# Graph attention over two layers: plain block products in the first unit of each layer, weight sums behind them

**Trace summary.** The page is one execution under the profiler, slowest core; times in us unless marked ns, Lnnn a source line. Parts: engine busy times, 40 slices in busy tenths (PEclk is TensorE's granted clock), DMA queues, the critical chain, the costliest instruction groups (busy, mean ns, idle before and its releaser), DMA issues.

```text
span 2402.9 us, 53382 instructions
## 1 busy us (share of the span) xinstructions
PE 2286.0 (95%) x21568; PEld 1812.0 (75%) x21568; DVE 1768.3 (74%) x3296; ACT 930.8 (39%) x1737; POOL 1018.1 (42%) x1056
## 2 busy tenths in 40 slices
PE   3699999999999999999778999999999999999996
PEld 2577778887777888777656887777788777778874
DVE  6587777777777777777766777777777777777776
ACT  4443434334333443433443433343433343333331
POOL 5644344344344434443654434433443443443320
PEclk9799999999999999999889999999999999999998
DMA  8234444443444344344434554445455544554531
GB/s 223 54 84 98 91 106 93 103 103 79 94 100 106 91 104 105 77 97 112 119 106 119 115 129 117 119 104 130 113 121 126 116 123 105 123 118 126 126 80 60
DMA packets 471190, 259.09 MB, mean 108 GB/s; under 512 B 416416, under 2 KB 420512, under 8 KB 470944
## 3 DMA queue, kind: packets, MB, share of 16 engines
q1 hardware_dynamic: 470944, 255.68, 44.5%
HBM read 104.60 MB, written 50.33 MB: 64 GB/s over the span
## 4 chain that ended last, share of the span: by engine, by line
PE 84%; DVE 6%; POOL 4%; issue 2%; DMA 2%; ACT 1%; SPq 1%; DVEq 0%; ACTq 0%; POOLq 0%
PE ps_a L1349 9%; PE ps_a L1353 9%; PE ps_a L1351 9%; PE ps_a L1363 5%; PE ps_a L1365 5%; PE ps_a L1367 5%; PE ps_b L1353 5%; PE ps_b L1349 5%; PE ps_b L1351 5%; PE ps_d L1353 2%; PE ps_d L1349 2%; PE ps_d L1351 2%; PE ps_b L1365 2%; PE ps_b L1363 2%; PE ps_b L1367 2%
## 5 line engine op out<-in xcount | busy, mean ns | idle before, releaser
L546 POOL TENSOR_TENSOR ring<-xr,ring 128x384 f16<-128x384 f32 x496 | 504.0, 1031 | 661.4 <-ACT ring L713 661.4
L1349 PE MATMUL ps_a<-hop,w_hi 128*128 128x256 f16 x2304 | 634.9, 276 | 46.7 <-DVE w_lo L916 32.0
L1351 PE MATMUL ps_a<-hop,w_hi 128*128 128x256 f16 x2304 | 634.6, 275 | 0.0
L1353 PE MATMUL ps_a<-hop,w_lo 128*128 128x256 f16 x2304 | 634.2, 275 | 0.0
L983 DVE TENSOR_TENSOR m_lo<-stage,m_hi 128x512 f16<-128x512 f32 x288 | 227.6, 790 | 142.0 <-ACT m_hi L754 141.8
L754 ACT ACTIVATE m_hi<-stage 128x512 f16<-128x512 f32 x288 | 180.4, 626 | 386.6 <-DVE stage L974 222.0
L1349 PE MATMUL ps_b<-hop,w_hi 128*128 128x256 f16 x1152 | 315.6, 274 | 6.7 <-DVE stage L968 6.7
L1351 PE MATMUL ps_b<-hop,w_hi 128*128 128x256 f16 x1152 | 315.4, 274 | 0.0
L1353 PE MATMUL ps_b<-hop,w_lo 128*128 128x256 f16 x1152 | 315.3, 274 | 0.0
L1349 PEld LDWEIGHTS ps_a<-hop,w_hi 128*128 128x128 f16 x2304 | 227.7, 99 | 88.0 <-issue 24.0
L713 ACT ACTIVATE ring<-xr 128x384 f16<-128x384 f32 x498 | 251.7, 511 | 73.5 <-DMA hop<-ring 58.3
(11 more groups left out here) (196 smaller groups left out, 5131.3 us busy)
## 6 DMA issues: line engine op xcount, KB each, us to landing
h_rows<-z SPq DMA_DIRECT2D x64, 384.0 KB, 3.3
xr<-h_rows SPq DMA_DIRECT2D x64, 384.0 KB, 3.8
xr<-x_rows SPq DMA_DIRECT2D x62, 384.0 KB, 4.1
res<-x_rows SPq DMA_DIRECT2D x62, 384.0 KB, 4.0
out<-z SPq DMA_DIRECT2D x62, 384.0 KB, 3.0
mask<-adj_rows SPq DMA_DIRECT2D x32, 256.0 KB, 2.7
hop<-ring SPq DMA_TRANSPOSE x499, 2.8
res<-w_chunks SPq DMA_DIRECT2D x12, 384.0 KB, 5.3
```

Source lines behind the costliest of these rows:

```text
L546: nc.gpsimd.tensor_tensor(to[:, 1, :], piece_at(pair_rows(r), i), to[:, 0, :], ALU.subtract).then_inc(s_lo, 1)
L1349: nc.tensor.matmul(to, w_hi[:, w, k, at], h[:, k, :], start=(fresh and oo == 0 and k == 0), stop=False, skip_group_check=True)
L1351: nc.tensor.matmul(to, w_hi[:, w, k, at], h[:, HK + k, :], start=False, stop=False, skip_group_check=True)
L1353: ins = nc.tensor.matmul(to, w_lo[:, w, k, at], h[:, k, :], start=False, stop=(k == HK - 1), skip_group_check=True)
```

**Timings so far.**

| | before |
|---|---|
| time, median of 3 (lowest, highest) | 2405.92 us (2404.8, 2406.25) |
| profiled execution: its time, its span | 2404.6 us, 2402.9 us |
| TensorE busy | 2286.0 us (95%) |
| VectorE busy | 1768.3 us (74%) |
| GpSimd busy | 1018.1 us (42%) |
| ScalarE busy | 930.8 us (39%) |
| chain that ended last | TensorE 84%, VectorE 6%, GpSimd 4%, issue 2%, DMA 2% |

**Task.**

```python
h = relu(layernorm(x))                       # x: 128 graphs x 64 nodes x 768
for l in range(2):
    m_left, m_right = h @ W_left[l].T, h @ W_right[l].T
    u_left  = einsum('bih,bjh->bij', h, m_left)  / sqrt(768)
    u_right = einsum('bih,bjh->bij', h, m_right) / sqrt(768)
    u = u_left * triu(adj, k=0) + u_right * swapaxes(triu(adj, k=1), 1, 2)
    e = exp(u) * adj
    attention = e / (e.sum(2, keepdims=True) + 1e-10)
    ctx = attention @ (h @ W_lin[l].T + b_lin[l])
    h = relu(layer_norm(ctx, ln_a[l], ln_b[l]))  # std with ddof=1, eps on std
out = x + h
```

**Modification.** In units 0 and 16 TensorE forms each block of a job from two plain block products (eight in place of seven), with a new fifth split of each weight chunk, B12, kept in buffers that are idle then. ScalarE and VectorE read a plain block straight from PSUM, without the combining steps. The sums are formed after the splits of the plain blocks: for the chunks 0 to 8 and 15 to 17 by VectorE, for 9 to 14 by GpSimd. Chunks 0 to 8 all get a landing buffer of their own. The rows of unit 0 (and of unit 16) are no longer summed into S1 to S4, which the seven products need. The second layer's chunks 9 to 11 are split in unit 15, the rest in unit 16.

```diff
+BLOCKS = {11: ((A11, 0), (A12, 1)), 22: ((A21, None), (A22, 6)), 12: ((A11, None), (A12, 6)),
+          21: ((A21, 0), (A22, 1))}
...
-        W_SLOT = (0, 1, 2, 3, 4, 5, 6, 0, 1) + (0, 1, 2, 0, 0, 5, 6, 0, 1)
+        W_SLOT = (3, 4, 5, 6, 1, 2, 7, 8, 9) + (0, 8, 0, 8, 0, 8, 0, 8, 1)
...
+        def blocks_of(chunks):
+            return [(c, step) for step in (0, 1, B12) for c in chunks]
+        def sums_of(chunks):
+            return [(c, step) for c in chunks for step in (2, 3)]
+        EXCHANGE = {16: blocks_of((9,)), 18: blocks_of((10,)), 20: sums_of((9,)), 22: sums_of((10,)),
+                    33: blocks_of((11,))}
+        V_BLOCKS = [(c, step) for c in (17, 15, 16) for step in (0, 1)]
+        V_B12 = [(c, B12) for c in (17, 15, 16)]
+        W_ORDER = (blocks_of((0, 1)) + blocks_of((2, 3)) + sums_of((0, 1)) + sums_of((2, 3)) + blocks_of((4, 5))
+                   + blocks_of((6, 7, 8)) + sums_of((4, 5)) + sums_of((6,)) + sums_of((7,)) + sums_of((8,)))
...
             def load_chunk(c):
                 if W_BEFORE[c] >= 0:
                     sp.wait_ge(s_w_lo, w_count(W_BEFORE[c], 3))
...
             def m_high(n, par, i, c):
...
+                if is_plain(n):
+                    act.wait_ge(s_p[BLOCK_COUNTS[c][1]], 5 * n + i + 1)
+                    nc.scalar.activation(m_at(m_hi, c), m_part(block_bank(par, i, c)), ACT.Copy, scale=INV
+                                         ).then_inc(s_m_hi, 1)
+                    return
...
+            def own_weight_sums(c):                     # VectorE
+                r, done = raw[W_SLOT[c]], 4 * OWN_SUMS.index(c)
+                b11, b21, b12, b22 = r[:, 0, 0:HK, :], r[:, 0, HK:K, :], r[:, 1, 0:HK, :], r[:, 1, HK:K, :]
+                dve.wait_ge(s_w_lo, w_count(c, B12))
+                nc.vector.tensor_tensor(b11, b12, b11, ALU.subtract).then_inc(s_wt_first, 1)
+                dve.wait_ge(s_wt_first, done + 1)
+                nc.vector.tensor_tensor(b12, b22, b12, ALU.subtract).then_inc(s_wt_first, 1)
+                dve.wait_ge(s_wt_first, done + 2)
+                nc.vector.tensor_tensor(b22, b22, b11, ALU.subtract).then_inc(s_wt_first, 1)
+                dve.wait_ge(s_wt_first, done + 3)
+                nc.vector.tensor_tensor(b21, b21, b22, ALU.subtract).then_inc(s_wt_first, 1)
...
+            def first_unit(n, par, r):                  # VectorE, unit 0
+                for step in (0, 1, B12):
+                    lo(2, step)
+                    lo(3, step)
+                m_low(n, par, 0, 11)
+                own_weight_sums(0)
+                x_stats(r, 0)
+                x_stats(r, 1)
+                m_low(n, par, 0, 22)
+                x_shift(r, 0)
+                own_weight_sums(1)
+                x_shift(r, 1)
+                weight_lo(0, 1)
+                m_low(n, par, 0, 12)
+                weight_lo(1, 1)
+                own_weight_sums(2)
+                own_weight_sums(3)
+                m_low(n, par, 0, 21)
+                weight_lo(2, 1)
+                weight_lo(3, 1)
+                m_low(n, par, 1, 11)
+                for step in (0, 1, B12):
+                    lo(4, step)
+                    lo(5, step)
+                m_low(n, par, 1, 22)
+                for step in (0, 1, B12):
+                    for c in (6, 7, 8):
+                        lo(c, step)
+                m_low(n, par, 1, 12)
...
+            def second_unit(n, par, r):                 # VectorE, unit 16
...
+                m_low(n, par, 1, 22)
+                blocks_lo(13)
+                m_low(n, par, 1, 12)
+                blocks_lo(14)
+                c_stats(n - 1, 3)
+                c_center(n - 1, 3)
+                c_affine(n - 1, 3)
+                m_low(n, par, 1, 21)
+                weight_lo(13, 1)
+                m_low(n, par, 2, 11)
+                weight_lo(14, 1)
+                for c, step in V_BLOCKS:
+                    lo(c, step)
+                m_low(n, par, 2, 22)
+                for c, step in V_B12:
+                    lo(c, step)
+                own_weight_sums(17)
+                m_low(n, par, 2, 12)
+                weight_lo(17, 1)
+                m_low(n, par, 2, 21)
+                own_weight_sums(15)
...
+            def m_block(n, par, i, c):                  # TensorE
+                pe.wait_ge(s_w_lo, split_of(n, i, c))
...
+                for second, (o, w) in enumerate(BLOCKS[c]):
...
+                    for oo in range(2):
...
+                        for k in range(HK):
...
+                            nc.tensor.matmul(to, high, h[:, k, :], start=(second == 0 and oo == 0 and k == 0),
+                                             stop=False, skip_group_check=True)
+                            nc.tensor.matmul(to, high, h[:, HK + k, :], start=False, stop=False,
+                                             skip_group_check=True)
+                            ins = nc.tensor.matmul(to, low, h[:, k, :], start=False, stop=(k == HK - 1),
+                                                   skip_group_check=True)
...
+            def plain_unit(n, par):                     # TensorE
+                m_block(n, par, 0, 11)
...
+                m_block(n, par, 0, 22)
+                next_context(n, 0)
+                m_block(n, par, 0, 12)
+                next_context(n, 1)
+                m_block(n, par, 0, 21)
+                m_block(n, par, 1, 11)
+                next_context(n, 2)
+                m_block(n, par, 1, 22)
+                scores(n, par, 0)
+                m_block(n, par, 1, 12)
+                next_context(n, 3)
+                m_block(n, par, 1, 21)
+                m_block(n, par, 2, 11)
+                m_block(n, par, 2, 22)
+                scores(n, par, 1)
+                m_block(n, par, 2, 12)
+                m_block(n, par, 2, 21)
...
```

**Predicted.** Weight preparation, not TensorE's own work, was taken to bound the kernel where the change acts. 66 us won back less 17 us of added products gave 49 us less: 2357 us, range 2331 to 2386 us.

**After the run.** The edit saved 1.1% of the run time.

The changed kernel takes 2378.69 us (median of 4 runs, 2374.55 to 2380.22) beside 2405.36 us (2404.33 to 2406.25) for the kernel before: a ratio of 0.9887, 95% interval 0.9869 to 0.9904. The profiled execution, the slowest of the four, took 2380.22 us, with a span of 2378.5 us; beside the profiled execution of the kernel before it is 24.4 us shorter. The prediction of 2357 us had the direction and held the time in its range, but 27 us were won of 49.

What follows compares the result with a forecast made beforehand.

Steps and rivals of the forecast that it cites:

- this chain: Plain units: split, four GpSimd sums (1.24 us and more each) and split again no longer stand before the second product.
- 56 us as lost between 20 and 160 us: Start: TensorE's 782 matmuls are 84 us of work in 140, at the rate between 200 and 360 us.
- a wait of 32.0 us on weight splits: Start: TensorE's wait on a VectorE weight split, read as saying what the lost time waits on.
- 66 of the 103 us lost would come back: 36 of 56 us at the start and 30 of 47 us at the change of layer return.
- m_lo would stand behind the sums in VectorE's queue: Plain units: some waits remain because m_lo, the split, stands behind VectorE's new sums; no separate size given.
- chunks would be loaded late: Second plain unit: some waits remain as two chunks load only when earlier ones are through; no separate size.
- The price of the eighth product: Plain units: one more product per block job costs TensorE 8.7 us a unit, 17 us in all.
- The way to the slower side: VectorE's new operations stand before m_lo, 79 us exposed, giving about 2416 us; chance of slower by over 0.2%: 0.04.
- 62 new VectorE operations at 1.27 us each: Two plain units: 44 sums and 18 more splits on VectorE, all at the rate while GpSimd works, 79 us.

**Why the prediction was right in direction and half as large as forecast.**

**Main cause of the gain: the weight sums no longer stand between the plain splits and the second product.** The change took 27 us off, 2378.7 us beside 2405.4. With nothing but the arithmetic of GpSimd's four sums a chunk cut, the kernel before took 2363.1 us beside 2407.5: the sums held it by 44 us, in the units in which weights are prepared (20.5 us in unit 0, 11.1 in unit 15, 10.2 in unit 16). The change forms the sums behind the products that can do without them. Behind its first matmul TensorE waits 1.0 us on the splits of the left and right weights in place of 10.6, units 0 and 1 together become 14.3 us shorter and units 15 to 17 together 15.5. The prediction named this chain, and here it was right. A part of the gain at the start has another cause: the first matmul starts after 16.2 us in place of 21.4, and with the sums cut from the kernel before it still started after 20.8.

Two things stay open. How much of the 44 us came from the sums' place ahead of the second split, and how much from VectorE's being slower beside them, is not shown; up to the first attention step VectorE's instructions took 12.8 us less without the sums. And the change also drops combining steps and the row sums of units 0 and 16; what these gave was not tried alone.

**One reading was wrong, though the cause that it pointed to was right.** The prediction counted 56 us as lost between 20 and 160 us and named for it a wait of 32.0 us on weight splits. Of these, 21.4 us were the wait for the first matmul, nearly all of it ahead of that stretch and hardly any of it behind sums (without them it was 20.8). TensorE stood idle 42 us in the stretch: 12.0 us on weight splits, 8.4 on m_lo (the low part of a product's result, that VectorE forms for the scores), 7.5 on blocks that VectorE combines, 6.5 on one that ScalarE handles, 6.1 on value splits and 1.8 on DMA. Its other waits there, of the kernel before:

```profile
PE ps_s L1464 <- DVE m_lo L983: 8.4, 3, 5.9
PE ps_b L1349 <- DVE stage L968: 6.7, 1, 6.7
PE ps_a L1349 <- ACT stage L737: 6.5, 1, 6.5
PE ps_a L1363 <- DVE wv_lo L916: 6.1, 2, 4.2
```

**The step that failed: that 66 of the 103 us lost would come back.** The forecast was 66 us back (36 at the start, 30 at the change of layer) less 17 us of added products, 49 us; 27 us came. Since the added products show as 3.7 us only, about 30 us came back in place of 66. The prediction did say that m_lo would stand behind the sums in VectorE's queue and that chunks would be loaded late; it put too small a price on both. The runs and the trace name what took the rest; each was tried alone, so the numbers need not add up:

- A queue order in unit 0 cost 10.6 us. VectorE stood still from 30.95 to 42.8 us on a one-column shift, which needs a power from GpSimd, which stood behind the triangle mask, which waited for rows loaded behind five weight chunks. With only the power put ahead of the mask the kernel took 2367.1 us beside 2407.5, and unit 0's first attention step came at 112.5 us in place of 123.1. The prediction did not see this wait, though the chain of the kernel before has the same order:

```profile
48.71 6.10 DMA mask<-adj_rows
54.88 1.26 POOL mask L574
56.14 0.52 POOL x_scale L540
56.68 0.17 DVE x_bias L956
```

- VectorE's own sums cost 10.2 us in unit 0 and 4.2 us in unit 16. With their arithmetic cut the changed kernel took 2359.7 us beside 2407.5. The work moved from one queue that TensorE waited for into another.
- GpSimd's sums of chunks 9 to 14 cost 8.6 us in unit 16: there a chunk can land only when the sums of the chunk two before it are split, and TensorE stands 7.0 us for the last ones. With these sums cut the changed kernel took 2361.6 us beside 2402.4. Putting the mask behind the first two of them, where GpSimd idled 26 us, gave 1.7 us, so idle time of GpSimd was not the limit.
- Unit 1's 6.5 us are read from the trace and were not tried. Chunk 8's sums and splits stand there in VectorE's program until 165.4 us; two transposes into the buffer that this chunk held wait for them, the next rows' load stands behind those in the DMA queue (168.1 us), VectorE waits 6.5 us for the rows, and TensorE 4.9 us for VectorE. Of the changed kernel, the DMA queue and VectorE:

```profile
168.11 1.05 SPq L433 DMA_DIRECT2D xr<-x_rows  x2
```

```profile
171.92 1.02 DVE L1143 BATCH_NORM_STATS2 x_bn<-xr 128x6 f32<-128x384 f32 x2 [6.50 <-DMA xr<-x_rows]
```

**The price of the eighth product was over-sized: 17 us were counted, 3.7 show.** The count of TensorE's work was sound, but it was taken as if TensorE paced the plain units. With one product less in every job of them the kernel took 2375.0 us beside 2407.5, against 2378.7 beside 2405.4, a difference that is not clear of noise; in the traces the last attention step came at 2343.7 in place of 2347.4 us, units 0 and 16 were 0.9 us shorter each, and TensorE's waits on m_lo in the first 165 us rose from 17.5 to 21.1 us. This error has the other sign and hid part of the first: with the products at 3.7 us and the rest as it was, the forecast would have been about 2344 us, some 35 us off in place of 22. That the two errors offset each other is luck.

**The way to the slower side did not come.** The prediction had all of 62 new VectorE operations at 1.27 us each, exposed. They are 66 (48 sums, not 44, and 18 splits), and most sums took 0.56 us; those that met GpSimd took up to 1.24.

**What to carry to other kernels.**

When work is moved off the chain that the slow engine waits for, ask whose queue it enters and what stands behind it there: the sums left GpSimd and stood in front of the low parts in VectorE's. A one-column operation that needs another engine's result is a wait like any other; before placing it, follow that engine's program back to the DMA it may be held by, and see what was issued ahead of that transfer. Price added matmuls only if the busy engine is the pacing one in that stage; a run with that work left out tells it in one number.

**What the runs showed of the hardware.**

TensorE's granted clock was lower in the kernel that left TensorE less work. From 20 to 125 us the changed kernel's TensorE was busy 85.3 us at 0.90; with one product less it was busy 76.8 us at 0.87, with the powers ahead of the mask 91.5 us at 0.97 (1.00 is its upper level, 2.4 GHz, and a mean below 1 holds time at the lower one, 1.2 GHz). So a run with work left out is not the same run minus that work: here TensorE's busy time fell by 8.5 us in the stretch, and unit 0 became only 0.9 us shorter. There is one profile of each kernel. These are the lines of the three: the changed one, the one with a product less, the one with the powers first (columns as in the stretches above).

```profile
20.00:125.00 105.00, 85.30 (x762) 68.03 (x762) 83.38 (x131) 46.07 (x82) 33.64 (x30) 0.90 0.43 116
```

```profile
20.00:125.00 105.00, 76.77 (x686) 60.84 (x687) 83.83 (x132) 45.68 (x81) 33.66 (x30) 0.87 0.42 116
```

```profile
20.00:125.00 105.00, 91.53 (x828) 73.09 (x829) 93.63 (x157) 48.64 (x86) 36.19 (x33) 0.97 0.43 117
```

VectorE takes longer while GpSimd works. The same split of 384 columns took VectorE 1.27 us at 68.30 us, while GpSimd formed two low parts (66.73 to 69.15 us), and 0.54 us right behind:

```profile
68.30 1.27 DVE L1099 SCALAR_TENSOR_TENSOR b_bc<-v_hi,b_bc 128x384 f16<-128x384 f32 x1
69.49 0.54 DVE L1099 SCALAR_TENSOR_TENSOR b_bc<-v_lo,b_bc 128x384 f16<-128x384 f32 x1
```

The Trainium skill, "SBUF — State Buffer", section "SBUF: two separate sides", states that the two share one pair of ports: of a VectorE instruction with two SBUF inputs and a GpSimd instruction that reads SBUF, the one that starts first holds the pair for its whole length, and the other waits. The trace agrees for this pair of splits: the first took 0.73 us longer and ended at 69.57 us, 0.42 us behind GpSimd, and the second, with GpSimd done, took 0.54 us.
